# Vision tower with attention and two expert layers on one core: keys and queries of a group evicted by ScalarE from both projection banks at once

### Which function is being tuned?

```python
h = tokens(x)                                     # patch projection, class token, times position table
h = h + layernorm(scan_mixer(layernorm0(h)))      # gated recurrence along the images, out projection
h = h + experts_top2(layernorm0(h))               # 8 experts, 128 -> 2*256 -> 128
h = h + attention(layernorm0(h), mask)            # layer 0 of attention: masked, 8 heads
z = layernorm0(h)
h = h + experts_top1(layernorm(z + attention(z))) # layer 1 of attention, then 8 experts 128 -> 512 -> 128

# attention, for both layers:
q = x @ W_Q + b_Q; k = x @ W_K + b_K; v = x @ W_V + b_V
p = softmax(where(mask, q k^T / sqrt(16), -inf))
out = (p @ v) @ W_O + b_O
```

### Which lines change?

The key job and the query job are no longer evicted per half. At half 0 ScalarE returns after the wait for `full` of bank 6. At half 1 it waits for `full` of bank 7 and then reads both banks with one access pattern: four instructions of 520 elements for the keys in place of eight of 260, one of 520 for the queries in place of two of 260. The last of them raises `empty` of bank 6; ScalarE waits for that itself and then raises `empty` of bank 7.

```diff
@@ attention_scalar, job(j, u)
-                half = slice(h * HALF, (h + 1) * HALF)
+                both = ps[:, 6:8, 0:HALF]
                 elif j[0] == "k":
+                    if h == 0:
+                        return
                     for x in range(4):
-                        last = act.activation(keys4[:, ub, 4 * h:4 * h + 4, x, :],
-                                              ps[:, bank, 0:HALF].rearrange("p (a s) -> p a s", s=S), ACT.Identity,
+                        last = act.activation(keys4[:, ub, :, x, :].rearrange("p (k a) s -> p k a s", k=2),
+                                              both.rearrange("p k (a s) -> p k a s", s=S), ACT.Identity,
                                               bias=key_bias[:, layer, x:x + 1], scale=frame[:, F_QUAD + x:F_QUAD + x + 1])
                 elif j[0] == "q":
-                    last = act.activation(qT[:, ub, half], ps[:, bank, 0:HALF], ACT.Identity, bias=cols[:, C:C + 1])
+                    if h == 0:
+                        return
+                    last = act.activation(qT[:, ub, :].rearrange("p (k n) -> p k n", k=2), both, ACT.Identity,
+                                          bias=cols[:, C:C + 1])
...
-                last.then_inc(job_empty[bank], 1)
+                if j[0] in "kq":
+                    last.then_inc(job_empty[6], 1)
+                    act.wait_ge(job_empty[6], job_use[j[0] + "0", u] + 1)
+                    act.sem_inc(job_empty[7], 1)
+                else:
+                    last.then_inc(job_empty[bank], 1)
```

### Where does the old version spend its time?

How to read it: one execution, slowest core, us unless ns; L and a number is a source line. 1 busy time by engine, 2 the same in 40 slices (tenths; PEclk the granted TensorE clock), 3 DMA queues, 4 the chain that set the end, 5 groups by cost and what they waited for, 6 DMA issues and landing times.

```text
span 1122.6 us, 23834 instructions
## 1 busy us (share of the span) xinstructions
PE 855.8 (76%) x7392; PEld 641.4 (57%) x7393; DVE 570.0 (51%) x2108; ACT 374.8 (33%) x1010; POOL 453.4 (40%) x524
## 2 busy tenths in 40 slices
PE   5789798843249997189999998999999986299700
PEld 2345454533149997056666666766776666199700
DVE  0288887776415555254555545455555544322222
ACT  0101101110125554054555555555444521055400
POOL 0122656555733331764455211122144435532175
PEclk9899989955569999567898999888777865599955
DMA  9654635000258885310000000000000000387323
GB/s 362 250 200 177 245 114 232 15 20 21 59 163 243 244 237 145 122 33 20 21 20 21 9 1 1 2 3 2 2 12 11 12 11 14 104 218 200 91 73 77
DMA packets 56264, 106.89 MB, mean 95 GB/s; under 512 B 10854, under 2 KB 32726, under 8 KB 52846
## 3 DMA queue, kind: packets, MB, share of 16 engines
q1 hardware_dynamic: 41064, 81.80, 22.2%
q0 software_dynamic: 11264, 20.17, 6.5%
q10 hardware_dynamic: 3846, 3.75, 1.1%
HBM read 88.75 MB, written 16.91 MB: 94 GB/s over the span
## 4 chain that ended last, share of the span: by engine, by line
PE 59%; POOL 11%; DVE 10%; issue 7%; ACT 6%; DMA 4%; ACTq 1%; POOLq 0%; DVEq 0%; SPq 0%
PE ps L979 9%; PE ps L987 7%; PE ps L1206 6%; POOL arena L1063 5%; ACT arena L1375 5%; PE ps L1172 5%; POOL slots L790 4%; PE ps L1204 4%; PE ps L1182 4%; PE ps L1234 4%; PE ps L447 3%; DMA regions<-in_regions 2%; PE ps L1225 2%; PE ps L1246 2%; PE ps L1238 2%
## 5 line engine op out<-in xcount | busy, mean ns | idle before, releaser
L447 PE MATMUL ps<-arena,wp 128*128 128x512 f32 (+1 forms) x304 | 144.7, 621 | 11.6 <-DMA wp<-in_wpr 11.6
L790 POOL DMA_INDIRECT slots<-xf_all,slot x120 | 124.3, 1036 | 44.4 <-issue 32.8
L979 PE MATMUL ps<-arena 128*128 128x128 f32 x896 | 122.0, 280 | 0.0
L311 POOL TENSOR_SCALAR spread<-mv 104x5 f32<-104x5 f32 x40 | 9.7, 242 | 273.9 <-DVE mv L298 273.8
L950 POOL DMA_DIRECT2D arena<-slots x112 | 60.8, 543 | 128.2 <-PE ps L970 94.2
L979 PEld LDWEIGHTS ps<-arena 128*128 128x128 f32 x896 | 111.7, 196 | 0.7
L447 PEld LDWEIGHTS ps<-arena,wp 128*128 128x128 f32 (+1 forms) x304 | 57.7, 199 | 74.8 <-issue 63.5
L1460 DVE TENSOR_REDUCE peak<-ps 128x8 f32<-128x520 f32 x64 | 44.7, 699 | 102.3 <-PE ps L1172 102.3
L987 PE MATMUL ps<-down_w,arena 128*128 x608 | 93.2, 287 | 1.9 <-DVE arena L1042 0.8
L1338 ACT ACTIVATE arena<-ps 128x640 f32<-128x640 f32 x64 | 45.1, 705 | 145.2 <-PE ps L1185 145.2
L1063 POOL DMA_INDIRECT arena<-results,slot_now x80 | 80.0, 1000 | 28.5 <-issue 21.1
(11 more groups left out here) (199 smaller groups left out, 1598.1 us busy)
## 6 DMA issues: line engine op xcount, KB each, us to landing
arena<-in_xa SPq DMA_DIRECT2D x24, 1536.0 KB, 11.1
arena<-in_up SPq DMA_DIRECT2D x112, 258.0 KB, 3.5
arena<-slots POOLq DMA_DIRECT2D x112, 64.0 KB, 3.3
results<-arena SPq DMA_DIRECT2D x56, 128.0 KB, 3.4
stored_out<-h_tok SPq DMA_DIRECT2D x8, 260.0 KB
down_w<-in_down SPq DMA_DIRECT2D x1, 2048.0 KB, 8.8
slots<-xf_all,slot POOLq DMA_INDIRECT x120, 2.4
arena<-results,slot_now POOLq DMA_INDIRECT x80, 2.5
```

The lines of the kernel that those rows point to most:

```text
L447: last = pe.matmul(ps[:, par, :], wp[0:rows_n, c, :], xs[0:rows_n, par, c, :], start=(c == 0), stop=(c == KF))
L790: pool.indirect_dma_start(out=d["slots"], out_offset=bass.IndirectOffsetOnAxis(ap=slot[:, k, t:t + 1], axis=0), in_=xf_all[:, t, :], in_of ...
L979: last = pe.matmul(ps[:, bank + r % 2, at * ET:(at + 1) * ET], up_w[:, r, f * D:(f + 1) * D], rowsT[:, r % 2, :], start=True, stop=True)
```

### What were the times without the change?

| | before |
|---|---|
| device time, median of 3 runs | 1122.57 us (1113.21 to 1125.37) |
| profiled execution, own time / span | 1124.24 us / 1122.6 us |
| mean granted TensorE clock | 0.81 of full |
| busy over the span: TensorE, VectorE, ScalarE, GpSimd | 76%, 51%, 33%, 40% |
| attention stage | about 489 to 924 us of the span |
| L1375 (keys evicted), busy | 60.6 us, 128 instructions |
| L1379 (queries evicted), mean of one | 479 ns |

### What was predicted before the run?

TensorE's own program order was taken to bound the kernel in attention. The queries' 11 to 15 us less the keys' 2 to 4 us gave about 8 to 12 us slower, plus some us for the clock: 1134 us, within 1120 and 1152.

### What happened to the run time?

The edit cost 5.8% of the run time.

The changed kernel took 1187.99 us (median; 1178.29 to 1202.27) beside 1123.97 us for the kernel before in the same comparison: ratio 1.0575, 95% interval 1.0449 to 1.07. It is 64 us slower; 1134 us was forecast, within 1120 to 1152. Medians here are of all executions of a kernel, while ratios and intervals leave out those in a slower state (over 1.5% above the kernel's fastest), so the two differ a little.

A forecast was written before the change was run, and what follows sets the result against it.

The forecast's parts named there:

- The keys: TensorE's stop before the transposes of step 2, behind the key evictions, shrinks 0.1 to 0.3 us a pass, 2 to 4 us in all.
- the queries' new stop: Before the output projection, TensorE waits for one eviction of both query halves: 0.7 to 1.0 us in about 15 passes, 11 to 15 us.
- the clock term: Around the output projection, another stop at half clock may lengthen such stretches, which adds some us.
- The strongest way to the other side: Shorter key stop keeps full clock in several passes, each spared stretch returning up to 3 us: near 1110 us; faster by over 1%: 0.10.

### Why was the prediction wrong?

**The main cause.** After the change the output projection, which follows the query job in TensorE's program order and reuses its banks, waits for one eviction of both query halves instead of one of the first half. That is a stop of 0.84 us in 14 passes, 11.8 us in all. In most of the first layer's passes it follows some 5 us after a longer stop (1.7 us, for the exponents behind the key evictions), during which the granted clock drops from 1.00 to 0.50, and the clock then stays there: the stretch at half clock is 17 us long, where it was 3.5 to 7 us. In attention the same matmuls keep TensorE busy 446.2 us instead of 406.6, 39.5 us more, and idle time adds 10.5 us. Four runs show it: the wait alone, with every ScalarE instruction as before, took 1179.75 us; a needless matmul in the place of the stop brought the whole change back from 1188 to 1129 us; merging only the queries took 1174 us; merging only the keys 1119 us, level with before.

**The keys: right in one pass, too much in total.** Forecast: half the instructions cost about 2.9 us instead of 3.79 (by the forecast's own 0.47 and 0.22 us an instruction it would be 2.8), but start about half a microsecond later, and ScalarE's wait for its own last eviction costs 0.1 to 0.2 us, so the stop shrinks by 0.1 to 0.3 us. In one pass of each kernel laid side by side the evictions took 2.82 us, started 0.51 us later, the wait for the last one took 0.17 us, and the stop went from 1.89 to 1.70 us. The total of that wait went only from 20.8 to 19.9 us, less than the 2 to 4 us forecast, and with the keys merged alone the kernel was at 0.9983 of before: a wash.

**Right: the queries' new stop.** Forecast: one eviction of 0.70 us and a stop of 0.7 to 1.0 us in about 15 passes, 11 to 15 us. Measured: 693 ns, 0.84 us, 14 passes, 11.8 us.

**Wrong: the clock term.** The sum gave the stop its own length and said that a longer half-clock stretch would add "some us". This is the step that failed, by its size: slower work added 39.5 us of busy time, more than three times the stops themselves. The rows for a better size were in the trace of before. In the pass that was read the projection ran at 0.50 until the clock rose at about 611, as the projection ended; in five other passes of the first layer the clock rose within 0.8 us of the projection's start (at 659.0 in the pass whose projection starts at 659.13). So the new stop was to stand about where the rise came, and what it does to the rise had to be asked and priced. In the seven passes of the first layer that can be laid side by side the half clock lasted 17 us a pass instead of 4.4 on average; at half speed the 12.7 us more are some 6 us of work, and the passes took 30.8 us instead of 25.0. The range ended at 1152 because no such case was worked out.

**The strongest way to the other side** was a shorter key stop that spares half-clock stretches, so that the kernel ends near 1110 us. A stop cut by a tenth, to 1.70 us, spared none in the first layer's steady passes. A stop filled down to 0.59 us does: the kernel before with three needless matmuls there took 1096.85 us, 2% less than before, with a mean clock of 0.94 in attention instead of 0.84, and from 501 to 767 us the clock did not fall once.

**The Trainium skill**, "TensorE: Matmul & The Clock Gate", section "What's actually happening", says that "the default state is throttled, and activity releases the throttle". By that rule a stop inside a stretch at half clock could cost more than one at full clock, by putting the release off. The runs agree in direction: the change with its 0.84 us stops cost 64 us (50 in the attention stage) where the key stop had begun such a stretch, and 14 to 22 us (18 in the attention stage) where that stop was filled down to 0.4 to 0.6 us. The page's table in that section has just the two levels of 1.2 and 2.4 GHz, and the half-microsecond windows of these traces show 0.50 and 1.00, with values between them only in windows that hold a change.

**What stays open.** Some 13 us of the difference between the two profiled executions come before attention: the input loads landed at 36.3 us before and 47.9 us after. The landing time differs from trace to trace without an order that the changes explain: 36.6 us with the queries merged alone and 36.7 us with the change and the filled key stop, 43.2 us with only the key stop filled, 47.7 to 48.0 us with the keys merged alone, with the wait alone and with the filled projection stop. The kernel with merged keys had the late landing and yet ended level with before, so no run shows it as part of the change's mechanism; with four timed runs of the changed kernel its share in the 64 us is not settled, and what the traces tie to the new stop is the 50 us of the attention stage. With the queries merged and the keys left per half, 38 of these 50 us came (473 us of attention instead of 435); why the merged keys, which cost nothing alone, go with the other 12 is open. Nor do the runs show why the clock rises after 17 us and not sooner or later.

### What carries over to other kernels?

Before merging two evictions, ask who waited for the first of them alone: a TensorE in program order that reuses that buffer next may inherit the whole merged duration as a stop (here 0.84 us for an eviction of 0.69 us). Price such a stop by the granted clock around it: where the clock mostly stayed at full, 14 stops of 0.84 us cost 14 to 22 us, and behind a stop that lowered the clock in most passes of the first layer the same change cost 64 (50 of them in the attention stage). When a profile shows the clock alternating with the loop, look for the stop that starts the stretch; filling it, even with needless matmuls, can pay (2% here), and work that is already there, moved into it, may be the better filling (not tried).

### What did the runs show of the hardware that was not expected?

- TensorE stayed at the half clock while busy without a break for some 11 us: from 566.7 to about 577.5 us in one pass of the changed kernel, after a stop of only 0.84 us. In the kernel before, without that stop, the clock rose some 7 us after it fell.
- The clock fell from 1.00 to 0.50 within a stop of 1.7 to 1.9 us: 1.5 us into it (at about 604.3) in one pass of the kernel before, 1.2 us into it (at about 560.5) in one of the changed kernel.
- A matmul without use made the kernel faster: 16 of them in the place of a stop gave back 59 us (1188 to 1129), 48 of them at the key stop of the kernel before 27 us (1123 to 1097).
- With the key stop filled down to 0.41 us, the clock stayed at full for 191 us on end (503 to 694 us), through seven stops of 0.84 us at the projection.
